# A recommendation tower on one core: a new order of TensorE's work behind the table lookups, weight loads in four parts, and the last feature transposes moved up

## The chip, the cores and the metric

One NeuronCore of a Trainium2 chip runs the whole kernel. The metric is the device time of one execution in microseconds (us); lower is better.

## The reference

For each of 512 samples, 27 rows of 128 numbers are looked up in 27 tables. All 351 pairwise dot products of the 27 rows, followed by 16 dense features, go through three layers:

```python
e = jnp.stack([tbl_0[ids[:, 0]], ..., tbl_26[ids[:, 26]]], axis=1)   # 512 x 27 x 128
dot = jnp.einsum('bnd,bmd->bnm', e, e)                               # 27 x 27 per sample, lower triangle kept
h = jnp.concatenate([z, dense_ctx], axis=1)                          # 351 + 16
h = jnp.maximum(h @ W_top1 + b_top1, 0.0)                            # 512
h = jnp.maximum(h @ W_top2 + b_top2, 0.0)                            # 256
y = h @ W_top3
```

All numbers are fp32.

## The kernel before

The batch is four tiles (t = 0 to 3) of 128 samples. Rows of a table reach the array `cols` (128 partitions, one column for each sample and table) in one of two ways.

- **Gather.** 17 tables, in groups of 4, 4, 4, 4 and 1 (q = 5t + g numbers them), are gathered by GpSimd with one indirect DMA for each table and tile into `rows` (L340; the last tile L346). TensorE transposes a group into `psT` (`turn_group`, L368, 4 records; the last group by `turn_last_group`, L378), and ScalarE or VectorE copies it to `cols` (`keep_group`; who does it is set by `by_dve`). Two banks of `psT` take turns.
- **Lookup.** 10 small tables are multiplied by a one-hot matrix. The loads `small` and `spread` come over SP's queue; ScalarE rounds the table to a high part (`split_high`), VectorE makes the low part (`split_low`), both make the one-hot columns `hots`, and TensorE multiplies (`lookup`, L404, L408 and L409). The last two of these tables, numbers 8 and 9, are looked up in halves of the batch (`lookup_half`, L430 and L431, 16 records each), the second halves later, and so is the second half of the batch for the seventeenth gathered table (number 10 in this count, `ALSO`).

Behind the lookups, for each tile: `gram_products(t, a, b)` makes the 27x27 products of samples (L544; one step of g is four samples and 8 records, as each fp32 product leaves two records; 32 steps a tile, 1024 records in all). `turn_blocks` (VectorE, L684 and L686) transposes the whole tile's products when the last is done. `pack_pairs` (ScalarE, L840) and `pack_wrapped` (VectorE, L714) copy them to `feat`. `turn_feat` (TensorE, L443, 3 records) transposes the features to `psH`, `keep_feat` (VectorE, L721) copies them, `layer1(t, units)` has 6 records a unit (L453) and four units, `keep_h1` is ScalarE's ReLU (L849), `layer2` has 8 records a unit (L492) and two units, `keep_h2` is ScalarE's (L870), `layer3` has 4 records (L516).

Every engine runs its instructions in the order written. TensorE's order is one list in the source; what follows the first halves of the lookups is that list. SP's queue is a loop that loads ids and tables three to four lookups ahead, and then `load_weights()`.

Of the kernel before, what the change touches and what calls it, by code (L numbers as in the profile page):

```python
# [6 lines left out]
BATCH = 512  # L7
# [9 lines left out]
HALVED = 2  # L17
# [20 lines left out]
def dlrm_tower(nc, dense_ctx, ids, first_table_ids, last_ids, onehot_ids, smalls, table, starts, W1, b1, W2, b2, W3, out):  # L38
# [6 lines left out]
    P = 128  # L45
# [4 lines left out]
    EACH = P // QUADS  # L50
# [5 lines left out]
    ALSO = NHOT  # L56
    GROUPS = [list(range(f, min(f + GROUP, NGATHER))) for f in range(0, NGATHER, GROUP)]
    NG = len(GROUPS)
    RING = 3
# [4 lines left out]
    NFULL = NHOT - HALVED  # L64
# [16 lines left out]
    with ctx:  # L81
# [30 lines left out]
        w1 = sb("w1", [P, KC, H1])  # L112
# [39 lines left out]
        def ps_half(i, h):  # L152

            if i == ALSO:
                return psG[0][:, 0, 0:BATCH // 2]
            at = (i - NFULL) * BATCH // 2
            return (psH[:, :, :].rearrange("p u n -> p (u n)") if h else psA[:, :])[:, at:at + BATCH // 2]

# [82 lines left out]

            return rows_at[:, SIZES.index(CHUNKS[i]), c:c + 1]

        AFTER = [[0], [1], [2], [], [3, 4], [5], [6], [7]]

        def by_dve(q):

            return q in (12, 14, 15, 17, 19)

        def by_act(q):  # L250

# [16 lines left out]
        @block.sync  # L268
        def _(sp):
            sp.dma_start(idx[:, :, :], ids.rearrange("(t p) f -> p t f", p=P)).then_inc(ids_in, 16)  # L270

            def load_ids(i):
                sp.dma_start(spread[:, i % RING, :], onehot_ids[i:i + 1, :].partition_broadcast(P)
                             ).then_inc(spread_in[i % RING], 16)

            def load_small(i):
                sp.dma_start(small[:, i % SMALLS, 0:CHUNKS[i], :], smalls[:, FIRST[i]:FIRST[i + 1], :]
                             ).then_inc(small_in[i % SMALLS], 16)

            def load_weights():  # L280
                sp.dma_start(feat[:, :, PAIRS:PAIRS + DENSE],
                             dense_ctx.rearrange("(t p) f -> p t f", p=P)).then_inc(dense_in, 16)
                sp.dma_start(w1[:, 0:KC - 1, :],
                             W1[0:(KC - 1) * P, :].rearrange("(c p) n -> p c n", p=P)).then_inc(w1_in, 16)
                sp.dma_start(w1[0:KLAST - 1, KC - 1, :], W1[(KC - 1) * P:PAIRS + DENSE, :]).then_inc(w1_in, 16)
                sp.dma_start(w1[KLAST - 1:KLAST, KC - 1, :], b1).then_inc(w1_in, 16)
                sp.dma_start(w2[:, :, :], W2.rearrange("(c p) n -> p c n", p=P)).then_inc(w2_in, 16)
                sp.dma_start(w3[:, :], W3).then_inc(w2_in, 16)
                sp.dma_start(b2c[:, :], b2).then_inc(w2_in, 16)

            sp.dma_start(first_ids[:, :], first_table_ids).then_inc(first_ids_in, 16)
            sp.dma_start(small[:, 0, 0:FIRST_LOAD, :], smalls[:, 0:FIRST_LOAD, :]).then_inc(front_in, 16)
            load_small(1)
            sp.dma_start(small[:, 0, FIRST_LOAD:CHUNKS[0], :], smalls[:, FIRST_LOAD:CHUNKS[0], :]
                         ).then_inc(small_in[0], 16)
            load_ids(1)
            sp.dma_start(last_idx[:, :], last_ids).then_inc(last_ids_in, 16)
            for i in range(2, RING):
                load_ids(i)
                load_small(i)  # L300
            load_ids(RING)
            for i in range(RING, SMALLS):
                load_small(i)
            for i in range(RING, NHOT + 1):
                sp.wait_ge(hot_made_dve, MADE_DVE[i - RING + 1])
                sp.wait_ge(hot_made_act, MADE_ACT[i - RING + 1])
                if i > RING:
                    load_ids(i)
                if i + SMALLS - RING < NHOT + 1:
                    old = i - RING  # L310
                    if old in DIRECT:
                        sp.wait_ge(hot_used, FIRST[old + 1])
                    else:
                        sp.wait_ge(low_made, SPLITS.index(old) + 1)
                    load_small(i + SMALLS - RING)
            load_weights()
            sp.wait_ge(y_kept, TILES)
            sp.dma_start(out, y[0:1, :]).then_inc(y_out, 16)
            sp.wait_ge(y_out, 16)
# [31 lines left out]
        def _(pe):  # L351
# [61 lines left out]
            def lookup_half(i, h):  # L413

                n = CHUNKS[i]
                s = SPLITS.index(i) % RING
                pe.wait_ge(low_made, SPLITS.index(i) + 1)
                if i == ALSO:
                    pe.wait_ge(blocks_turned, 2)
                for c in range(n):  # L420
                    if i == ALSO and c < BY_DVE[i]:
                        pe.wait_ge(also_made_dve, c + 1)
                    elif i == ALSO:
                        pe.wait_ge(also_made_act, c - BY_DVE[i] + 1)
                    elif c < BY_DVE[i]:
                        pe.wait_ge(half_made_dve, (h * HALVED + i - NFULL) * BY_DVE[i] + c + 1)
                    else:
                        pe.wait_ge(half_made_act, (h * HALVED + i - NFULL) * BY_ACT[i] + c - BY_DVE[i] + 1)
                    chosen = half_hot(i, c, h)[:, 0, 0:BATCH // 2]
                    nc.tensor.matmul(ps_half(i, h), high[:, s, c, :], chosen, start=(c == 0), stop=False)  # L430
                    last = nc.tensor.matmul(ps_half(i, h), low[:, s, c, :], chosen, start=False, stop=(c == n - 1))  # L431
                last.then_inc(also_looked if i == ALSO else half_looked, 1)
# [52 lines left out]
            def layer2(t, units):  # L485
                if t > 0:
                    pe.wait_ge(y_kept, t)
                for u in units:
                    for c in range(U1):
                        if u == 0 and c == 0:  # L490
# [70 lines left out]
                    turn_group(q // NG, q % NG)  # L561
            for i in range(NFULL, NHOT):
                lookup_half(i, 0)
            gram_products(0, 0, 8)
            turn_group(1, 3)
            gram_products(0, 8, 12)
            turn_group(1, 4)
            lookup_half(NFULL, 1)
            turn_group(2, 0)
            gram_products(0, 12, EACH)  # L570
            lookup_half(NFULL + 1, 1)
            gram_products(1, 0, 14)
            pe.wait_ge(pads_set, 1)
            pe.wait_ge(dense_in, 16)
            turn_feat(0)
            gram_products(1, 14, 20)
            pe.wait_ge(w1_in, 48)
            layer1(0, (0,))
            turn_group(2, 1)
            gram_products(1, 20, 26)  # L580
            layer1(0, (1,))
            gram_products(1, 26, EACH)
            layer1(0, (2, 3))
            lookup_half(ALSO, 1)
            turn_group(2, 2)
            pe.wait_ge(w2_in, 48)
            layer2(0, (0,))
            turn_feat(1)
            layer2(0, (1,))
            layer1(1, (0, 1))  # L590
            turn_group(2, 3)
            layer3(0)
            layer1(1, (2,))
            gram_products(2, 0, 6)
            layer1(1, (3,))
            gram_products(2, 6, 14)
            layer2(1, (0,))
            gram_products(2, 14, EACH)
            layer2(1, (1,))
            turn_group(3, 1)  # L600
            layer3(1)
            turn_feat(2)
            gram_products(3, 0, 8)
            layer1(2, (0, 1))
            turn_group(3, 2)
            layer1(2, (2, 3))
            gram_products(3, 8, 16)
            turn_group(3, 3)
            layer2(2, (0,))
            turn_last_group()  # L610
            gram_products(3, 16, 24)
            gram_products(3, 24, EACH)
            layer2(2, (1,))
            turn_last_feat(0)
            layer3(2)
            open_layer1((0, 1))
            turn_last_feat(1)
            turn_last_feat(2)
            open_layer1((2, 3))
            close_layer1()  # L620
            layer2_last()
            layer3(3)
# [47 lines left out]
        def _(dve):  # L670
# [145 lines left out]
            keep_y(0)  # L816
            turn_blocks(2)
            pack_wrapped(2)
            keep_y(1)
            keep_feat(2)  # L820
            keep_group(17)
            keep_front()
            turn_last_blocks()
            pack_wrapped(3)
# [7 lines left out]
        def _(act):  # L832
# [125 lines left out]
            keep_lookups(NFULL - 2, 2)  # L958
            make_half(NFULL, 1)
            keep_halves(0)  # L960
            make_half(NFULL + 1, 1)
            keep_group(8)
            keep_group(9)
            split_high(ALSO)
            keep_group(10)
            make_also()
            pack_pairs(0)
            keep_halves(1)
            keep_group(11)
            pack_pairs(1)  # L970
            keep_h1(0)
            keep_also()
            act.wait_ge(w2_in, 48)
            keep_h2(0, (0, 1))
            keep_group(13)
            keep_h1(1)
            keep_h2(1, (0, 1))
            pack_pairs(2)
            keep_group(16)
            keep_h1(2)  # L980
            keep_group(18)
            keep_h2(2, (0,))
            keep_back()
            pack_pairs(3)
# [57 lines left out]
```

## Time and profile before

| what | value |
|---|---|
| median of 3 runs | 108.19 us (108.06 to 108.29) |
| the profiled execution | 108.0 us |
| its span in the profile | 106.3 us |
| TensorE busy, records | 97.5 us (92%), 1502 |
| VectorE busy | 69.0 us (65%) |
| ScalarE busy | 58.7 us (55%) |
| GpSimd busy | 66.3 us (62%) |
| mean HBM rate | 135 GB/s |

The span is the profiler's window from the first to the last instruction; the 1.7 us between it and the execution's time lie around it. TensorE's busy time counts matmuls whose ends overlap the next, so times between two starts are what its work costs. An "idle before" in a row is put down to the latest event that the profile shows; "issue" means that it shows none.

### The profile page before, as it was taken

How to read it: one execution, taken by the hardware profiler on the slowest of the kernel's cores; microseconds unless marked ns; L12 is line 12 of the kernel's file. 1: busy time of each engine (PE TensorE's matmuls, PEld its weight loads, DVE VectorE, ACT ScalarE, POOL GpSimd, SP SyncE). 2: the span in 40 equal slices, each digit the busy share in tenths (PEclk: the TensorE clock that was granted, in tenths of full speed). 3: DMA queues.
4: the chain of work that ended last, by engine and by line, in shares of the span. 5: the costliest groups of instructions: out<-in, count | busy, mean ns of one | idle time of the engine just before them, and what ended most of it. 6: DMA issues, size and time to landing. Idle time of an engine off the chain costs nothing.

```text
span 106.3 us, 3496 instructions
## 1 busy us (share of the span) xinstructions
PE 97.5 (92%) x1502; PEld 76.8 (72%) x1502; DVE 69.0 (65%) x140; ACT 58.7 (55%) x91; POOL 66.3 (62%) x73
## 2 busy tenths in 40 slices
PE   4999999989999999999798698899999689999992
PEld 4664478868445888899586587699988469896980
DVE  3599999999999999999989442072110082217123
ACT  5297799998995999879865140132222050254210
POOL 2777777777777777787777777777777772000000
PEclk9999999999999999999999999999999999999999
DMA  1988958986851999799532212221112122000000
GB/s 22 278 234 326 374 123 299 293 300 126 298 161 49 229 321 273 223 204 322 135 92 54 57 49 56 56 69 54 54 51 56 49 49 56 6 0 6 6 0 1
DMA packets 7703, 14.37 MB, mean 135 GB/s; under 512 B 2934, under 2 KB 3446, under 8 KB 7688
## 3 DMA queue, kind: packets, MB, share of 16 engines
q1 hardware_dynamic: 5576, 9.82, 31.0%
q0 software_dynamic: 2112, 4.33, 14.7%
q8 instruction: 12, 0.20, 0.8%
q14 instruction: 3, 0.02, 0.1%
HBM read 14.14 MB, written 0.00 MB: 133 GB/s over the span
## 4 chain that ended last, share of the span: by engine, by line
PE 58%; POOL 18%; DMA 9%; issue 9%; DVE 2%; ACT 1%; DVEq 0%; ACTq 0%; POOLq 0%
POOL rows L340 18%; PE psG L544 10%; PE psH L453 9%; DMA rows<-table_dram,idx 7%; PE psG L404 6%; PE psG L409 5%; PE psG L408 5%; PE psT L368 5%; PE psA L492 5%; DMA idx<-ids_dram 2%; PE psA L516 2%; PE psG L504 1%; PE psH L443 1%; PE psH L430 1%; DVE featT L721 1%
## 5 line engine op out<-in xcount | busy, mean ns | idle before, releaser
L340 POOL DMA_INDIRECT rows<-table_dram,idx x50 | 50.4, 1008 | 16.5 <-issue 14.6
L759 DVE TENSOR_SCALAR hots<-spread,row_no 128x513 fp32r<-128x513 int32 x42 | 28.0, 733 | 0.0
L408 PE MATMUL psG<-hots,high 128*128 128x512 f32 x48 | 19.3, 403 | 0.0
L409 PE MATMUL psG<-hots,low 128*128 128x512 f32 x48 | 18.9, 394 | 0.0
L346 POOL DMA_INDIRECT rows<-table_dram,last_idx x16 | 15.1, 943 | 4.9 <-issue 4.9
L544 PE MATMUL psG<-cols 128*27 128x27 f32 x1024 | 13.6, 192 | 3.4 <-issue 3.0
L544 PEld LDWEIGHTS psG<-cols 128*27 128x27 f32 x1024 | 11.1, 104 | 6.5 <-issue 5.3
L404 PE MATMUL psG<-hots,small 128*128 128x512 f32 x32 | 15.0, 624 | 0.0
L835 ACT COPY cols<-psT 128x512 f32<-128x512 f32 (+1 forms) x15 | 8.3, 560 | 9.2 <-PE psT L368 9.0
L684 DVE STREAM_TRANSPOSE turned<-psG 128x864 f32<-128x864 f32 x3 | 3.2, 1083 | 13.5 <-PE psG L544 13.5
L404 PEld LDWEIGHTS psG<-hots,small 128*128 128x128 f32 x32 | 6.5, 206 | 7.3 <-issue 6.0
L744 DVE TENSOR_TENSOR low<-small,high 128x1024 fp32r<-128x1024 f32 x9 | 10.9, 1212 | 0.4 <-ACT high L878 0.4
L453 PE MATMUL psH<-featT,w 128*128 128x128 f32 (+1 forms) x72 | 10.3, 286 | 0.5 <-DVE featT L721 0.3
L368 PE MATMUL psT<-ident,rows 128*128 128x128 f32 x62 | 9.7, 277 | 0.8 <-DMA rows<-table_dram,idx 0.8
L409 PEld LDWEIGHTS psG<-hots,low 128*128 128x128 f32 x48 | 9.0, 188 | 1.9
L408 PEld LDWEIGHTS psG<-hots,high 128*128 128x128 f32 x48 | 9.0, 188 | 1.8
L892 ACT ACTIVATE hots<-spread,row_neg 128x513 fp32r<-128x513 int32 x14 | 9.4, 718 | 1.4 <-DMA spread<-onehot_ids_dram 0.7
L878 ACT CAST high<-small 128x1024 fp32r<-128x1024 f32 x9 | 9.5, 1057 | 0.8 <-DMA small<-smalls_dram 0.8
L368 PEld LDWEIGHTS psT<-ident,rows 128*128 128x128 f32 x62 | 7.3, 141 | 3.2 <-DMA rows<-table_dram,idx 1.5
L453 PEld LDWEIGHTS psH<-featT,w 128*128 128x128 f32 (+1 forms) x72 | 8.7, 190 | 1.2 <-issue 0.9
L775 DVE TENSOR_SCALAR hots<-spread,row_no 128x258 fp32r<-128x258 int32 x24 | 9.5, 472 | 0.0
L896 ACT ACTIVATE hots<-hots 128x1026 fp32r<-128x1026 f32 (+1 forms) x8 | 8.5, 1063 | 0.7
(99 smaller groups left out, 122.4 us busy)
## 6 DMA issues: line engine op xcount, KB each, us to landing
small<-smalls_dram SPq DMA_DIRECT2D x10, 512.0 KB, 5.5
spread<-onehot_ids_dram SPq DMA_DIRECT2D x10, 261.0 KB, 4.7
w<-w_dram SPq DMA_DIRECT2D x2, 512.0 KB, 6.1
rows<-table_dram,idx POOLq DMA_INDIRECT x50
small<-smalls_dram SPq DMA_DIRECT2D x2, 256.0 KB, 3.8
rows<-table_dram,last_idx POOLq DMA_INDIRECT x16, 2.5
w<-w_dram SPq DMA_DIRECT2D x1, 222.0 KB
idx<-ids_dram SPq DMA_DIRECT2D x1, 54.0 KB, 2.0
```

The costliest lines, as they stand in the source:

```text
L340: pool.indirect_dma_start(rows[:, t % ROW_TILES, s, :], None, table, bass.IndirectOffsetOnAxis(ap=idx[:, t, f:f + 1], axis=0), element_off ...
L346: pool.indirect_dma_start(rows[:, LAST % ROW_TILES, m, :], None, table, bass.IndirectOffsetOnAxis(ap=last_idx[:, m:m + 1], axis=0)).then_i ...
L368: last = nc.tensor.transpose(psT[q % 2][:, i, :], rows[:, t % ROW_TILES, f, :], ident[:, :])
L404: last = nc.tensor.matmul(ps_lookup(i), small[:, i % SMALLS, c, :], chosen.bitcast(fp32), start=(c == 0), stop=(c == n - 1))
L408: nc.tensor.matmul(ps_lookup(i), high[:, s, c, :], chosen, start=(c == 0), stop=False)
L409: last = nc.tensor.matmul(ps_lookup(i), low[:, s, c, :], chosen, start=False, stop=(c == n - 1))
L453: last = nc.tensor.matmul(h1_ps(t, u), w1[0:k, c, u * P:(u + 1) * P], featT[0:k, c, :], start=(c == 0), stop=(c == KC - 1))
L544: last = nc.tensor.matmul(gram_ps(t, g)[j * SLOT:j * SLOT + TABLES, :], cols[:, b, 0:TABLES], cols[:, b, 0:TABLES], start=True, stop=True)
L744: nc.vector.tensor_tensor(low[:, s % RING, 0:CHUNKS[i], :], small[:, i % SMALLS, 0:CHUNKS[i], :], high[:, s % RING, 0:CHUNKS[i], :].bitcas ...
L759: nc.vector.tensor_scalar(hot(i, c)[:, 0, 0:WIDE], ids_of(i), row_of(row_no, i, c), None, ALU.is_equal).then_inc(hot_made_dve, 1)
L775: nc.vector.tensor_scalar(half_hot(i, c, h)[:, 0, :], half_ids(i, h), row_of(row_no, i, c), None, ALU.is_equal).then_inc(half_made_dve, 1)
L878: nc.scalar.copy(high[:, s % RING, 0:CHUNKS[i], :], small[:, i % SMALLS, 0:CHUNKS[i], :]).then_inc(high_made, 1)
```

## The change

Three things change.

1. TensorE's list behind the lookups is reordered. Groups of products of 4 to 8 steps stand between half lookups and between single units of layer 1, where before up to 20 steps stood in a row. The third group of tile 1 (q = 7) is transposed behind the first half lookups, and not behind lookup 7. The half lookup of table 10 comes before tile 0's layers and goes to `psA`, not `psG[0]`. The two units of tile 0's layer 2 stand together in front of the transposes of tile 1's features.
2. The weights. W1's first two chunks are loaded inside SP's loop, in its rounds 5 and 7; the rest of W1, its bias, W3 and the dense features at the loop's end; W2 after the first half lookups are done.
3. At the end, the transposes of the last tile's features 1 and 2 stand in front of all four units of layer 1's first chunk, where they stood between the second and the third.

ScalarE's order follows (`keep_halves(1)`, `make_also`, `keep_also`, `keep_group(7)`, `keep_group(16)` and `keep_h1(0)` move), and the copy of group 17 goes from VectorE to ScalarE.

```diff
-                return psG[0][:, 0, 0:BATCH // 2]
+                return psA[:, 0:BATCH // 2]
...
-        AFTER = [[0], [1], [2], [], [3, 4], [5], [6], [7]]
+        AFTER = [[0], [1], [2], [], [3, 4], [5], [6], []]
...
-            return q in (12, 14, 15, 17, 19)
+            return q in (12, 14, 15, 19)
...
-                sp.dma_start(w1[:, 0:KC - 1, :],
-                             W1[0:(KC - 1) * P, :].rearrange("(c p) n -> p c n", p=P)).then_inc(w1_in, 16)
...
-                sp.dma_start(w2[:, :, :], W2.rearrange("(c p) n -> p c n", p=P)).then_inc(w2_in, 16)
...
+                if i in (RING + 2, RING + 4):
+                    load_w1((i - RING) // 2 - 1)
+            sp.wait_ge(hot_made_dve, MADE_DVE[NFULL])
             load_weights()
+            sp.wait_ge(half_looked, HALVED)
+            sp.dma_start(w2[:, :, :], W2.rearrange("(c p) n -> p c n", p=P)).then_inc(w2_in, 16)
...
-                    pe.wait_ge(blocks_turned, 2)
+                    pe.wait_ge(halves_kept, 1)
...
+                else:
+                    pe.wait_ge(also_kept, 1)
...
+            turn_group(1, 2)
             gram_products(0, 0, 8)
             turn_group(1, 3)
             gram_products(0, 8, 12)
             turn_group(1, 4)
             lookup_half(NFULL, 1)
+            gram_products(0, 12, 18)
+            lookup_half(NFULL + 1, 1)
+            gram_products(0, 18, 24)
             turn_group(2, 0)
-            gram_products(0, 12, EACH)
-            lookup_half(NFULL + 1, 1)
-            gram_products(1, 0, 14)
+            gram_products(0, 24, EACH)
+            gram_products(1, 0, 8)
+            lookup_half(ALSO, 1)
+            turn_group(2, 1)
             pe.wait_ge(pads_set, 1)
             pe.wait_ge(dense_in, 16)
             turn_feat(0)
-            gram_products(1, 14, 20)
-            pe.wait_ge(w1_in, 48)
+            gram_products(1, 8, 14)
+            pe.wait_ge(w1_in, 64)
             layer1(0, (0,))
-            turn_group(2, 1)
-            gram_products(1, 20, 26)
+            gram_products(1, 14, 18)
             layer1(0, (1,))
+            gram_products(1, 18, 22)
+            layer1(0, (2,))
+            gram_products(1, 22, 26)
+            layer1(0, (3,))
             gram_products(1, 26, EACH)
-            layer1(0, (2, 3))
-            lookup_half(ALSO, 1)
             turn_group(2, 2)
             pe.wait_ge(w2_in, 48)
-            layer2(0, (0,))
+            layer2(0, (0, 1))
             turn_feat(1)
-            layer2(0, (1,))
-            layer1(1, (0, 1))
             turn_group(2, 3)
             layer3(0)
+            layer1(1, (0,))
+            gram_products(2, 0, 4)
+            layer1(1, (1,))
+            gram_products(2, 4, 8)
             layer1(1, (2,))
-            gram_products(2, 0, 6)
+            gram_products(2, 8, 12)
             layer1(1, (3,))
-            gram_products(2, 6, 14)
+            gram_products(2, 12, 18)
+            turn_group(3, 1)
+            gram_products(2, 18, 24)
             layer2(1, (0,))
-            gram_products(2, 14, EACH)
+            gram_products(2, 24, 28)
             layer2(1, (1,))
-            turn_group(3, 1)
+            gram_products(2, 28, EACH)
+            gram_products(3, 0, 8)
+            turn_group(3, 2)
             layer3(1)
             turn_feat(2)
-            gram_products(3, 0, 8)
+            gram_products(3, 8, 16)
             layer1(2, (0, 1))
-            turn_group(3, 2)
+            turn_group(3, 3)
             layer1(2, (2, 3))
-            gram_products(3, 8, 16)
-            turn_group(3, 3)
+            gram_products(3, 16, 22)
             layer2(2, (0,))
             turn_last_group()
-            gram_products(3, 16, 24)
+            gram_products(3, 22, 24)
             gram_products(3, 24, EACH)
...
-            open_layer1((0, 1))
             turn_last_feat(1)
             turn_last_feat(2)
-            open_layer1((2, 3))
+            open_layer1((0, 1, 2, 3))
```

## Rows read from the trace of the kernel before

**Rows 1.** TensorE from 51 to 73 us: start, us, what, idle before.

```profile
51.69 0.73 PE L544 MATMUL psG<-cols 128*27 128x27 f32 x64 [0.73 <-issue]
...
56.13 0.66 PE L368 MATMUL psT<-ident,rows 128*128 128x128 f32 x4 [0.51 <-DMA rows<-table_dram,idx]
56.72 1.95 PE L544 MATMUL psG<-cols 128*27 128x27 f32 x142
59.73 0.32 PE L544 MATMUL psG<-cols 128*27 128x27 f32 x18 [1.06 <-issue]
...
66.23 0.73 PE L544 MATMUL psG<-cols 128*27 128x27 f32 x47
67.29 0.21 PE L544 MATMUL psG<-cols 128*27 128x27 f32 x1 [0.33 <-issue]
67.43 0.94 PE L453 MATMUL psH<-featT,w 128*128 128x128 f32 x6
68.29 0.76 PE L544 MATMUL psG<-cols 128*27 128x27 f32 x48
68.98 1.60 PE L453 MATMUL psH<-featT,w 128*128 128x128 f32 x12
70.34 0.36 PE L430 MATMUL psG<-hots,high 128*128 128x256 f32 x1
...
72.35 0.60 PE L368 MATMUL psT<-ident,rows 128*128 128x128 f32 x4
```

**Rows 2.** TensorE from 84 to 97 us, same columns.

```profile
84.50 0.36 PE L544 MATMUL psG<-cols 128*27 128x27 f32 x22 [0.92 <-issue]
...
85.79 0.60 PE L368 MATMUL psT<-ident,rows 128*128 128x128 f32 x4
86.67 0.60 PE L516 MATMUL psA<-h,w 128*1 128x128 f32 x4 [0.28 <-ACT h L870]
...
94.33 0.63 PE L378 MATMUL psT<-ident,rows 128*128 128x128 f32 x4
94.89 1.35 PE L544 MATMUL psG<-cols 128*27 128x27 f32 x128
96.17 1.16 PE L492 MATMUL psH<-h,w 128*128 128x128 f32 x8
```

**Rows 3.** TensorE's weight loads, from 91 to 99 us.

```profile
91.27 0.85 PEld L453 LDWEIGHTS psH<-featT,w 112*128 112x128 f32 x7 [0.30 <-issue]
...
98.37 0.52 PEld L470 LDWEIGHTS psT<-featT,w 128*128 128x128 f32 x4 [0.23 <-ACT featT L862]
```

**Rows 4.** DMA queues over the span: queue, packets, MB, share of 16 engines.

```profile
q8 instruction: 12, 0.20, 0.8%
```

**Rows 5.** The same from 57.0 to 57.2 us, then from 88.4 to 88.6 us.

```profile
q8 instruction: 1, 0.02, 43.6%
...
q8 instruction: 1, 0.02, 43.1%
```

**Rows 6.** VectorE from 69 to 72 us.

```profile
69.41 1.08 DVE L684 STREAM_TRANSPOSE turned<-psG 128x864 f32<-128x864 f32 x1 [4.60 <-PE psG L544]
70.41 0.57 DVE L686 STREAM_TRANSPOSE turned<-psG 128x416 f32<-128x416 f32 x1
71.02 0.48 DVE L714 COPY feat<-turned 128x169 f32<-128x169 f32 x1
```

**Rows 7.** ScalarE, two copies that TensorE waits for.

```profile
50.99 0.60 ACT L940 COPY cols<-psA 128x512 f32<-128x512 f32 x1 [0.32 <-PE psA L431]
...
95.00 0.37 ACT L857 COPY cols<-psT 128x256 f32<-128x256 f32 x1
```

**Rows 8.** A gather (POOL), SP's issue before the new load, and TensorE behind them.

```profile
18.22 0.94 POOL L340 DMA_INDIRECT rows<-table_dram,idx  x1 [0.30 <-issue]
...
19.21 0.43 SPq L277 DMA_DIRECT2D small<-smalls_dram  x1
...
22.58 0.66 PE L368 MATMUL psT<-ident,rows 128*128 128x128 f32 x4 [0.33 <-DMA rows<-table_dram,idx]
```

**Rows 9.** GpSimd's last gather.

```profile
87.40 0.94 POOL L346 DMA_INDIRECT rows<-table_dram,last_idx  x1 [0.30 <-issue]
```

More of the change, by code:

```diff
@@ L278, in load_small, with load_w1 @@
                              ).then_inc(small_in[i % SMALLS], 16)
+            def load_w1(c):
+                sp.dma_start(w1[:, c, :], W1[c * P:(c + 1) * P, :]).then_inc(w1_in, 16)
             def load_weights():
@@ L818, in _ @@
             pack_wrapped(2)
+            keep_feat(2)
             keep_y(1)
-            keep_feat(2)
-            keep_group(17)
             keep_front()
@@ L960, in _ @@
             keep_halves(0)
+            keep_group(7)
             make_half(NFULL + 1, 1)
@@ L964, in _ @@
             split_high(ALSO)
+            keep_halves(1)
+            make_also()
             keep_group(10)
-            make_also()
             pack_pairs(0)
-            keep_halves(1)
+            keep_also()
             keep_group(11)
+            keep_h1(0)
             pack_pairs(1)
-            keep_h1(0)
-            keep_also()
             act.wait_ge(w2_in, 48)
@@ L976, in _ @@
             keep_h1(1)
+            keep_group(16)
             keep_h2(1, (0, 1))
             pack_pairs(2)
-            keep_group(16)
+            keep_group(17)
+            keep_group(18)
             keep_h1(2)
-            keep_group(18)
             keep_h2(2, (0,))
```

## The prediction

> **What bounds the kernel now.** I read the page first: TensorE is busy for 92% of the span. Then the chain that ended last, which gives its first half mostly to GpSimd's gathers and TensorE, and from the transposes at 56.13 us [rows 1] on almost only TensorE. So from there to the end the kernel is TensorE's list plus the gaps in it, and I went through TensorE's timeline from 46 us on for every gap. The reader sees four kinds [rows 1 to 3]: one of 0.73 us at 51.69 that ends just behind ScalarE's copy of the first half lookups (50.99 + 0.60 us [rows 7]); one of 0.51 us on a gather at 56.13; short ones on ScalarE or VectorE; and four that the profile gives to "issue", 1.06 us at 59.73, 0.33 at 67.29, 0.92 at 84.50 and 0.30 at 91.27. The last four are 2.6 us, and no wait in the source stands at their places: three are inside a row of products.
>
> **What the issue gaps are.** I counted TensorE's records in the order of the source. From the first gap to the second there are 254, from there to the third 380, from there to the fourth 126: two, three and one times 127. The page counts 12 transfers of 0.20 MB on the instruction queue [rows 4], one for about 125 of the 1502 records. I looked for them in narrow windows of the DMA view: one starts within 57.0 to 57.2 us and takes 43.6% of 16 engines for 0.2 us, so 1.4 us of one engine, and 59.73 comes 2.6 us behind it; one starts at 88.4 to 88.6 and 91.27 comes 2.8 us behind [rows 5]. So the instructions come in blocks of about 127 records, and a block that is used up before the next has come costs the rest. A block of products alone takes 127 x 13.7 ns (1.95 us / 142 [rows 1]) = 1.75 us; it began at about 56.9 (15 records into the 142) and the next was there at 59.73, 2.8 us later. In 59.73 to 67.29, two blocks went by with a gap only at the end: 3.8 us each. I take 2.8 to 3.9 us as what a block must last.
>
> The Trainium skill ("Runtime: NRT & Kernel Launch", section on instruction fetch mechanics) says the same of the size, 16 KiB blocks of 256 instructions fetched while the current one executes, but it calls the fetch hidden because instructions are dispatched more slowly than it fills. The trace disagrees for products, where a block goes in 1.75 us. By the page these gaps would be something else and would stay; that is rival D.
>
> **Stage A, 51.69 to 72.35 us (20.66 us).** All work of this stretch is in the new one too: the rest of tile 0's products, tile 1's, three half lookups, tile 0's layer 1. It ends in the new order with the last product of tile 1. Its start does not move: the transposes of group 7 leave their place behind lookup 7 and fill part of the 0.73 us gap, but the first half lookups run at VectorE's pace of one-hot columns by 50 us and end as before, and the copy at 50.99 follows them. Removed:
> - the wait for the gather, 0.51: `turn_group(2, 0)` comes some 3 us later, behind another half lookup, and the gather is there;
> - the 1.06 gap;
> - 0.51 at the second gap (48 records took 67.43 - 66.23 = 1.20 us, where 48 others took 68.98 - 68.29 = 0.69 [rows 1]).
>
> Added: four single units of layer 1 for two singles and a pair. A single before products costs 68.29 - 67.43 = 0.86, a pair 70.34 - 68.98 = 1.36, so 4 x 0.86 - (2 x 0.86 + 1.36) = 0.36; and about 0.04 for a half lookup before products. Products between them I price as now, 0.69 for 48, 0.44 to 0.46 for 32. The wait for the copied features of tile 0, 0.27 now, I leave as it is (the same 48 products stand before it). Sum: -2.08 + 0.40 = **-1.68 us**.
>
> **Stage B, to the end of tile 3's products (96.17 us).** Removed: 0.92, 0.30, and 0.43 before layer 3 of tile 1 (four transposes from 85.79 to 86.67 = 0.88 for 0.45 of work [rows 2]). Layer 1 of tile 1 becomes four singles too: +0.36. Four waits come or grow, because less work now stands behind the last product of a tile or in front of its user:
> - `turn_feat(1)`: VectorE starts 69.41 - 68.98 = 0.43 behind the last product and is done at 71.50 [rows 6], 2.5 us in all. Behind it stand a group of transposes (0.45) and 16 records of layer 2 (1.8). Wait 0.3.
> - `turn_feat(2)`: the same 2.5 us against 64 products (0.66 to 0.88), transposes 0.45 and layer 3's 0.5. Wait 0.75.
> - `layer2(2, (0,))`: ScalarE's ReLU of 512 columns, 0.60 like its copy [rows 7], and 0.2 to 0.3 to and fro, against 48 products, 0.66. Wait 0.2.
> - `gram_products(3, 24, 32)` needs ScalarE's copy of the last half group, done at 95.37, 1.04 behind 94.33 [rows 2, 7]; before it stand 0.56 of transposes and now 16 products, 0.2, where 64 stood. With a signal of 0.1, wait 0.35.
>
> Sum: -1.65 + 0.36 + 1.60 = **+0.31 us**.
>
> **The end.** With features 1 and 2 turned first, the 0.23 us of the weight load on ScalarE's copy at 98.37 [rows 3] is covered, but VectorE's packing of that stretch ends no earlier. Between 0 and 0.2; I take **-0.1**.
>
> **Loads.** Nothing. W1 is first used one unit of layer 1 and 48 products before 67.43, W2 behind 72.35 [rows 1], and W2 is asked for when the first half lookups end, some 20 us earlier. GpSimd is not moved: its last gather starts at 87.40 [rows 9] and lands some 2.5 to 3 us later; the new order wants it at about 93. If that slack of 2 us were gone it would be the bound. ScalarE's moved steps lie in its idle time; each is ready before its reader by at least 0.3 us in my walk.
>
> **Sum.** -1.68 + 0.31 - 0.10 = -1.47: 108.0 - 1.47 = 106.53 for the profiled execution, and the runs' median stands 0.19 above it: **106.7 us**.
>
> **The rivals.**
> - A, the forecast: the issue gaps go, waits on VectorE and ScalarE come. Its own range 106.1 to 107.3. Chance 0.50.
> - B, products get cheaper when other work stands between them. For it: the 128 at 94.89 take 1.28 us, 10 ns each, and the 64 at 51.69 some 0.66 [rows 1, 2]. Against: 48 behind a single unit of layer 1 take 0.69. If all 832 other records of products went at 10.3 ns and not at 13.7, 2.8 us less, of which the waits for VectorE and ScalarE take back about half: 106.7 - 1.3 = 105.4. Chance 0.20.
> - C, a late block. The new blocks last, by my count, 3.8 us (110 products 1.5, transposes 0.5, 14 records of layer 2 1.8) to 4.3 us: above 2.8 to 3.9, but not by much. For it: from 84.50 to 91.27, one block came 6.8 us after the one before [rows 2, 3], since its transfer began only at 88.4 [rows 5]. If one of the new blocks is as late, it costs 6.8 - 3.8 = 3.0 us: 109.7, slower. It decides from 1.5 us on, that is from a block that takes 5.3 us. Chance 0.09. Against: it happened once in twelve. A milder form, 0.1 us at each of ten blocks, gives 107.7: chance 0.08.
> - D, the gaps are not of the instructions' coming and stay: 1.06, 0.51, 0.92 and 0.30 come back, 2.8, and would cover some 0.7 of the new waits: 106.7 + 2.1 = 108.8. Slower. For it only the missing mechanism; against it the distances of 127. Chance 0.05.
> - E, W1's first part delays a gather. It goes out behind the issue at 19.21, while the gather of 18.22 is under way, which is late already: TensorE waits 0.33 us for it until 22.58 [rows 8]. One more us there would be half eaten by the slack of the first half lookups (0.3 at VectorE's pace and 0.36 of the moved transposes): +0.3 to +0.6, 107.1. Chance 0.04.
> - F, the new waits swallow it all (each of the four 0.35 more): 108.1. Chance 0.04.
>
> **Range and chances.** A measurement of this kernel tells 0.2% (0.2 us) from no change. Faster: A, B, E and the milder C, less a margin at A's and C's edges: 0.80. Same: F and the edges: 0.06. Slower: severe C, D and part of F: 0.14. The range takes in B on the one side and the milder C on the other: 105.3 to 107.9.
>
> **What the profile after would show.** Right: no "issue" gap over 0.3 us on TensorE behind 52 us; instruction transfers about 4 us apart; TensorE begins the transposes of group (2, 2) at about 70.7; waits of 0.3 and 0.75 us in front of the second and third `turn_feat`; the last L544 ends near 94.9. Wrong: an issue gap of a us at a new place (C), gaps as large as before (D), 32 products behind a unit of layer 1 in 0.35 us (B), a longer wait at 22.6 us (E).

## The result, and the profile after

The changed kernel takes 106.66 us (median of four timed executions, 106.35 to 109.51) against 108.22 us before. The ratio is 0.9844, with a 95% interval of 0.9807 to 0.9880: about 1.6% or 1.7 us less. The forecast was 106.7. Executions that are over 1.5% above the fastest of their kernel, two of six here (109.51 and 108.87 us), are left out of every ratio, but the median of 106.66 has the first of them in it: the other four took 106.35 to 106.97. The profile that came with the result is of the execution of 109.51 us, so the profile read first is of a later, usual execution of the same kernel (106.5 us, span 104.8; label e4 below). Its first line of the page, and TensorE's timeline where rows 1 to 3 stood, with start, length, what, and idle before:

```profile
PE 98.6 (94%) x1502; PEld 77.2 (74%) x1502; DVE 68.2 (65%) x139; ACT 59.1 (56%) x92; POOL 66.6 (64%) x73
```

```profile
51.81 0.73 PE L551 MATMUL psG<-cols 128*27 128x27 f32 x64 [0.30 <-issue]
...
55.61 0.34 PE L551 MATMUL psG<-cols 128*27 128x27 f32 x19
56.64 0.41 PE L551 MATMUL psG<-cols 128*27 128x27 f32 x29 [0.68 <-issue]
...
69.04 0.42 PE L551 MATMUL psG<-cols 128*27 128x27 f32 x32
69.39 0.94 PE L458 MATMUL psH<-featT,w 128*128 128x128 f32 x6
70.25 0.77 PE L551 MATMUL psG<-cols 128*27 128x27 f32 x48
70.96 0.66 PE L373 MATMUL psT<-ident,rows 128*128 128x128 f32 x4
71.45 1.95 PE L499 MATMUL psA<-h,w 128*128 128x128 f32 x16
73.30 0.52 PE L448 MATMUL psH<-ident,feat 128*128 128x128 f32 x3
...
85.55 0.60 PE L523 MATMUL psA<-h,w 128*1 128x128 f32 x4
86.42 0.52 PE L448 MATMUL psH<-ident,feat 128*128 128x128 f32 x3 [0.27 <-issue]
...
91.00 0.60 PE L551 MATMUL psG<-cols 128*27 128x27 f32 x48
91.93 1.13 PE L499 MATMUL psA<-h,w 128*128 128x128 f32 x8 [0.33 <-ACT h L865]
92.90 0.60 PE L383 MATMUL psT<-ident,rows 128*128 128x128 f32 x4
93.43 0.31 PE L551 MATMUL psG<-cols 128*27 128x27 f32 x16
94.05 0.73 PE L551 MATMUL psG<-cols 128*27 128x27 f32 x64 [0.31 <-ACT cols L873]
94.71 1.16 PE L499 MATMUL psH<-h,w 128*128 128x128 f32 x8
```

The gaps of 1.06, 0.33, 0.92 and 0.30 us [rows 1 to 3] are gone, and so is the wait for the gather at 56.13. Three waits stand before layer 2, the last products and the third feature transposes, as forecast. What was not forecast is a gap of 0.68 us at 56.64, inside a group of 48 products; the prediction's sign of being right, no such gap over 0.3 us, failed here. Stage A takes 70.96 - 51.81 = 19.15 us where it took 20.66, stage B 94.71 - 70.96 = 23.75 where it took 23.82.

The profile of the execution of 109.51 us shows something else, early in the lookups (timeline, then stretches of 2 us with busy time of TensorE, weight loads, VectorE, ScalarE and GpSimd, the granted clock, and DMA):

```profile
24.43 0.92 PE L373 MATMUL psT<-ident,rows 128*128 128x128 f32 x4 [2.32 <-DMA rows<-table_dram,idx]
```

```profile
22.00:24.00 2.00, 0.11 (x1) 0.00 (x0) 2.00 (x4) 1.06 (x1) 1.39 (x2) 1.00 0.79 244
24.00:26.00 2.00, 1.57 (x6) 1.38 (x7) 2.00 (x4) 0.61 (x2) 1.44 (x2) 0.67 0.89 314
26.00:28.00 2.00, 2.00 (x6) 1.61 (x5) 2.00 (x4) 0.92 (x1) 1.65 (x2) 0.50 0.87 318
```

The transposes that waited 0.33 us for the gather of 18.22 [rows 8] waited 2.32 us here, TensorE stood still, and then its granted clock was 0.67 and 0.50 in the two stretches behind the wait: in all some 3.3 of these 4 us at the lower of its two levels, 1.2 GHz. The span was 107.8.

### The profile page after: what moved, and what is told of

The parts are those of the page before. It is cut to its first block, busy times and chain, and to the rows that moved or that the text cites. A ratio compares the mean times of both kernels' runs of the same rounds, so it can differ in the third digit from the quotient of the medians.

```text
span 107.8 us, 3498 instructions
## 1 busy us (share of the span) xinstructions
PE 98.7 (92%) x1502; PEld 77.8 (72%) x1502; DVE 68.4 (63%) x139; ACT 59.0 (55%) x92; POOL 67.5 (63%) x73
## 4 chain that ended last, share of the span: by engine, by line
PE 69%; POOL 11%; DMA 8%; issue 6%; ACT 2%; DVE 2%; ACTq 0%; DVEq 0%
POOL rows L345 11%; PE psG L551 10%; PE psH L458 9%; PE psG L413 8%; PE psG L414 7%; PE psT L373 7%; PE psG L409 6%; DMA rows<-table_dram,idx 6%; PE psA L499 5%; PE psA L435 3%; PE psA L436 3%; DMA idx<-ids_dram 2%; PE psH L435 2%; PE psH L436 2%; PE psA L523 2%
## 5 line engine op out<-in xcount | busy, mean ns | idle before, releaser
L345 POOL DMA_INDIRECT rows<-table_dram,idx x50 | 51.6, 1033 | 16.8 <-issue 14.6
L413 PE MATMUL psG<-hots,high 128*128 128x512 f32 x48 | 20.3, 423 | 0.0
L414 PE MATMUL psG<-hots,low 128*128 128x512 f32 x48 | 19.6, 409 | 0.0
L414 PEld LDWEIGHTS psG<-hots,low 128*128 128x128 f32 x48 | 9.6, 200 | 2.0
L413 PEld LDWEIGHTS psG<-hots,high 128*128 128x128 f32 x48 | 9.6, 200 | 2.0
```

The lines of the kernel that those rows point to most:

```text
L345: pool.indirect_dma_start(rows[:, t % ROW_TILES, s, :], None, table, bass.IndirectOffsetOnAxis(ap=idx[:, t, f:f + 1], axis=0), element_off ...
L413: nc.tensor.matmul(ps_lookup(i), high[:, s, c, :], chosen, start=(c == 0), stop=False)
L414: last = nc.tensor.matmul(ps_lookup(i), low[:, s, c, :], chosen, start=False, stop=(c == n - 1))
```

## The experiments

Twelve runs of nine kernels followed. Kernels that ran together share the executions of the kernel before. These spread more than at first, for instance 106.88 to 109.82 us over 20 of them, so a few tenths between two kernels are read from profiles. A profile has a limit too: it shows one execution, and two of the same kernel, e1 and e1b below, differ by 1.5 us.

**The parts alone.** e1 is the changed kernel with the loads of the kernel before (and TensorE waits for the number of loads that belongs to them):

```diff
-                if i in (RING + 2, RING + 4):
-                    load_w1((i - RING) // 2 - 1)
-            sp.wait_ge(hot_made_dve, MADE_DVE[NFULL])
             load_weights()      # with W1 and W2 in it, as before
-            sp.wait_ge(half_looked, HALVED)
-            sp.dma_start(w2[:, :, :], ...)
```

e2 is the kernel before with these lines added, e3 the kernel before with the last transposes moved, e4 the changed kernel once more.

> The changed kernel with the loads of the kernel before: all of W1 and W2 in one go behind SP's loop. If the loads are worth nothing, as the prediction has it, and only put a gather at risk: 106.3 to 106.7 us, the first wait for a gather (group 2 of tile 0, near 22.6 us) 0.3 to 0.5 us, and no execution above 107.2. If the spread loads gave part of the gain (rival): 107.2 or more. The issue gap that the changed kernel shows at 59.4 us stays, 0.5 to 0.9 us, if it comes from the instructions' blocks; it goes, if it comes from W2's load.

> The kernel before with the spread weight loads alone. By my account of the sum: 108.2 in most executions. If W1's first part behind SP's fifth round delays the gather of 18.2 us, some executions are 1.5 to 3 us longer, with a wait of 2 us or more before the transposes at 22.6 us and TensorE's granted clock down behind it. If the longer executions of the changed kernel have another cause, none here is above 108.6.

> The kernel before with only the last feature transposes in front of all of layer 1's first chunk. Prediction: 0 to 0.2 us less, 108.1. If VectorE's packing is the later one, TensorE waits for it in front of feature 1 for 0.1 us or more and nothing is gained, or up to 0.2 us is lost.

> The changed kernel once more, for its profile and for how often an execution is long. 106.4 to 106.7 in most executions; about one in three near 109 if the late gather is a matter of chance at each execution. A profile without the late gather shows TensorE's products beginning near 51.7 us and the last L551 ending near 94.9.

| kernel | median, range, us | ratio to before |
|---|---|---|
| e1, order only | 105.18, 105.11 to 106.70 | 0.9742 [0.9690, 0.9794] |
| e2, loads only | 108.77, 107.75 to 109.21 | 1.0071 [1.0032, 1.0110] |
| e3, last transposes only | 107.22, 106.85 to 108.53 | 0.9918 [0.9886, 0.9950] |
| e4, changed | 106.38, 106.34 to 106.50 | 0.9833 [0.9792, 0.9873] |

The expectation for the loads was wrong: they cost. With the new order they cost 106.38 - 105.18 = 1.2 us. With the old one it is 0.7%, from this one comparison alone. e2 has no execution that stands 1.5 us above the others and e4 none near 109, so the late gather of 2.32 us was not seen again.

e3 was suspicious: 0.8% for a move that its profile puts at 0.04 us (layer 3 of tile 2 to the last layer 2, 97.99 to 101.63, against 97.85 to 101.53 before). It was run again:

> The kernel before with only the last transposes moved, once more on another call. Its profile showed the end (from layer 3 of tile 2 to the last layer 2) at 3.64 us against 3.68. So 0.0 to 0.1 us less than before is expected, ratio 0.999; the 0.9918 of the first time would be chance in this chip's spread. If the ratio is 0.992 again, the move is worth 0.8 us and my reading of the trace misses it.

This time the ratio is 1.0017 [0.9982, 1.0053]. The move is worth nothing that can be measured. The first interval was too narrow, and as e2's 0.7% is a difference of the same size that was measured once, it isn't firm either.

**Which load costs.** e7 takes only the wait in front of W2's load away; e8 puts W1's two chunks behind SP's loop and leaves W2 held back; e1b repeats e1.

> The changed kernel with W2's load no longer held back until the first half lookups are done; W1's two parts stay in SP's loop. Theory: W2's 512 KB, moved at 51 to 54 us, delayed an instruction transfer (54.0 us, where the kernel with the old loads has it at 52.6), which is the gap of 0.68 us in the middle of tile 0's products; it goes here, and the time falls by 0.5 to 0.8 us to 105.6 to 105.9. Rival, W1's parts cost it all: 106.3 and the gap stays.

> The changed kernel with W1's two chunks behind SP's loop, W2 held back as in the change. Theory: the gap of 0.7 us in tile 0's products stays, no execution waits 2 us for the gather of 18.2 us, and what W1's first part costs in usual executions, some 0.5 us, is gone: 105.8. Rival, W2 alone is at fault: 106.3.

> The new order with the old loads once more, for its spread and a profile of a usual execution: 105.1 to 105.3 in most. If it is 1.2 us below the changed kernel again, the spread loads cost 1.2 us. Its profile should show no issue gap over 0.3 us behind 51 us, and no 0.6 us wait for the single gather near 54 us.

Measured: e7 106.35 (105.23 to 106.83, ratio 0.9814), e8 106.65 (106.38 to 107.67, ratio 0.9884), e1b 105.25 (105.14 to 107.41, ratio 0.9760 [0.9695, 0.9825]). Going back on one half of the spread loading alone doesn't bring back the 105.2 reliably: each of the two halves by itself leaves the median at 106.3 or more, so their costs don't simply add up. The gap inside the 48 products goes with W2. In e8, where W2 is held back, it is there; in e7 the same 48 products stand in one piece:

```profile
57.50 0.41 PE L551 MATMUL psG<-cols 128*27 128x27 f32 x29 [0.93 <-issue]
```

```profile
56.10 0.69 PE L550 MATMUL psG<-cols 128*27 128x27 f32 x48
```

All profiles of the new order agree: 0.68 (e4), 0.93 (e8) and 0.76 us (the execution of 109.51 us) with W2 held back, no gap there in the five without (e1, e1b, e7, e9, e9b). Why, the DMA view shows. First the loads' queue in 53 to 54 us and the instruction transfer in 54.0 to 54.2 us of e4, where W2 goes out at about 51; then the loads in 53 to 54 us and the same transfer in 52.6 to 52.8 us of e1b (packets, MB, share of 16 engines):

```profile
q1 hardware_dynamic: 338, 0.35, 98.6%
...
q8 instruction: 1, 0.02, 29.0%
```

```profile
q1 hardware_dynamic: 45, 0.05, 16.7%
...
q8 instruction: 1, 0.02, 47.9%
```

TensorE begins this stretch at 51.8 in both. With W2 on the engines the block of instructions starts 1.4 us later, and the products go on 2.5 us behind it, at 56.64; without it, it is there in time. How an engine chooses between the two queues, no run shows. What W1's first part costs is not settled: e7's profile has a 0.34 us wait for a gather near 54 us and its times are scattered, but e1's profile (of an execution of 106.70 us), with no early W1, has one of 0.63 there too.

**Are the gaps a matter of the instruction count?** e5 and e6 edit the kernel before:

```diff
+            gram_products(0, 0, 5)          # e5: 40 records more
             gram_products(0, 0, 8)
...
-            gram_products(0, 12, EACH)      # e6
-            lookup_half(NFULL + 1, 1)
+            gram_products(0, 12, 20)
+            lookup_half(NFULL + 1, 1)
+            gram_products(0, 20, EACH)
```

> The kernel before with 40 records more in front of tile 0's products: the first five steps are done twice, with the same result. If the issue gaps stand at fixed counts of instructions, each gap comes 40 records earlier in the work: in the row of 160 products behind 102 and not 142; in the row of 48 (tile 1's 20 to 26) behind 7 and not 47; in the row of 144 of tile 2 behind 82 and not 122. If they depend on the work or the time instead (rival), they stay at 142, 47 and 122 or shift otherwise. Time about 0.5 us more.

> The kernel before with one move: the second half lookup of table 9 stands in the middle of tile 0's 20 steps and not behind them. By the theory of blocks of 127 records the gap of 1.06 us at record 142 shrinks to 0 to 0.3, and since tile 0's last 12 steps and tile 1's 14 now stand in one row, a gap of 0.7 to 1.2 us comes about 93 records into tile 1's products: the time stays within 0.3 us. Rival, a long row of products by itself stalls, wherever it is: also a gap, but some 140 records into the new row of 208, which is record 44 of tile 1.

e6 took 107.89 (ratio 0.9999 [0.9952, 1.0045]). Its profile:

```profile
59.30 2.92 PE L544 MATMUL psG<-cols 128*27 128x27 f32 x190
63.32 0.35 PE L544 MATMUL psG<-cols 128*27 128x27 f32 x18 [1.10 <-issue]
```

The gap left record 142 of tile 0's row and stands behind record 190 - 96 = 94 of tile 1's row; 93 was expected, and the rival's 44 is out. e5 (one execution, 110.17 us, where 0.5 us above the kernel before was expected):

```profile
53.65 0.41 PE L544 MATMUL psG<-cols 128*27 128x27 f32 x28
55.64 0.24 PE L544 MATMUL psG<-cols 128*27 128x27 f32 x4 [1.58 <-issue]
...
83.36 1.12 PE L544 MATMUL psG<-cols 128*27 128x27 f32 x81
84.94 0.77 PE L544 MATMUL psG<-cols 128*27 128x27 f32 x63 [0.47 <-issue]
...
95.31 1.32 PE L544 MATMUL psG<-cols 128*27 128x27 f32 x125
98.17 0.24 PE L544 MATMUL psG<-cols 128*27 128x27 f32 x3 [1.54 <-issue]
```

The last gap moved from 122 to 81, where 82 was expected. The two expected at 102 and 7 were absent: a new one of 1.58 us stood one block ahead of the first, where the added products had made that block almost pure products, and the work after it ran at the lower clock (granted 0.57 from 56 to 60 us), so the next block lasted longer. For the one expected at 7 this is no reason, as the clock is back at 1.00 there; its absence stays open. There is another new gap, of 1.54 us, that the expectation had not listed: it stands behind record 125 of tile 3's last 128 products, where the count gives 127. In the kernel before this place lay in layer 2 and had no gap; the 40 records moved it into a row of products. The place goes by the count of instructions. Whether a gap opens there goes by how long the block before it lasts, as far as these profiles show, and, as W2's load shows, by how soon the transfer starts; no run tests the first alone.

**The waits of stage B.** e9 is e1 with two moves (ScalarE's copy for the last products goes in front of its ReLU of layer 2 with them), e9b the same kernel again:

```diff
             layer3(1)
+            turn_group(3, 3)
             turn_feat(2)
             gram_products(3, 8, 16)
-            layer1(2, (0, 1))
-            turn_group(3, 3)
-            layer1(2, (2, 3))
-            gram_products(3, 16, 22)
-            layer2(2, (0,))
+            layer1(2, (0, 1, 2, 3))
             turn_last_group()
-            gram_products(3, 22, 24)
+            gram_products(3, 16, 24)
+            layer2(2, (0,))
             gram_products(3, 24, EACH)
...
+            keep_back()
             keep_h2(2, (0,))
-            keep_back()
```

> The new order with the old loads and two moves: the fourth group of tile 3 is transposed in front of tile 2's feature transposes, and the last group and 64 products stand between layer 1 and layer 2 of tile 2. If the waits of 0.35, 0.39 and 0.45 us before the feature transposes, layer 2 and the last products are what the new order lost to VectorE and ScalarE, they go: 1.0 to 1.2 us less than the new order with old loads, 104.0 to 104.2. Rival: the last gather, which starts at about 87.4 us, lands after the place that wants it at about 91, and half of it is lost: 104.6 or more.

> The same kernel as e9_filled_waits, for a profile of a usual execution (105.0; the first profile was of one of 106.15). Its traced waits are gone, yet it is only 0.1 to 0.2 us below the new order with old loads, where 0.8 was to be had. If the last gather is now the bound, the profile shows TensorE waiting 0.3 to 0.7 us for a DMA in front of the last group's transposes near 90.5 us. If it shows no such wait, the loss is elsewhere and stays open.

e9 took 105.10 (104.93 to 106.15, ratio 0.9738 [0.9681, 0.9794]), e9b 105.33 (ratio 0.9777 [0.9700, 0.9853]). First e1b, then e9b, and last one row of e1:

```profile
84.27 0.60 PE L518 MATMUL psA<-h,w 128*1 128x128 f32 x4
...
90.66 1.13 PE L494 MATMUL psA<-h,w 128*128 128x128 f32 x8 [0.33 <-ACT h L860]
...
93.43 1.16 PE L494 MATMUL psH<-h,w 128*128 128x128 f32 x8
```

```profile
53.63 0.33 PE L368 MATMUL psT<-ident,rows 128*128 128x128 f32 x1 [0.27 <-DMA rows<-table_dram,idx]
...
85.48 0.60 PE L518 MATMUL psA<-h,w 128*1 128x128 f32 x4
...
87.73 2.94 PE L453 MATMUL psH<-featT,w 128*128 128x128 f32 x24
90.52 0.60 PE L378 MATMUL psT<-ident,rows 128*128 128x128 f32 x4
...
93.47 1.16 PE L494 MATMUL psH<-h,w 128*128 128x128 f32 x8
```

```profile
85.76 0.60 PE L518 MATMUL psA<-h,w 128*1 128x128 f32 x4
```

From layer 3 of tile 1 to the end of the products it takes 93.47 - 85.48 = 7.99 us instead of 93.43 - 84.27 = 9.16: 1.17 less, all that was expected, and no wait for the last gather at 90.52. Yet the profiled execution comes to this place 1.2 us later than e1b's, over work that is the same in both; the wait of 0.27 us for a gather at 53.63 is a part. e1, the same kernel as e1b, comes to it even later in its profile, at 85.76, so the work ahead varies by 1.5 us between executions. The rival (the last gather) is out for this profile; what makes the stretch ahead longer, and why e9's usual executions have all lost what stage B gained, stays open. e9 has the lowest time of all, but it is not clearly faster than e1.

## Why the prediction was right, point by point

The time was right (106.7 against 106.66) and so was the direction, but the agreement in size is partly luck: the order was worth 1.3 us more than forecast, and the loads, priced at nothing, took 1.2 of it back. Against the usual executions of the changed kernel (106.38 in e4) the forecast is 0.3 us too high.

- **The issue gaps.** Right, in cause and in place: e6 put one within one record of where a count of 127 said, and the gap in e4 stands 127 records ahead, in the order of the source, of where the gap of 59.73 stood before. The Trainium skill ("Runtime: NRT & Kernel Launch", section on instruction fetch mechanics) has blocks of 16 KiB and 256 instructions; the 12 transfers of 0.20 MB and the distance of 127 records, each a weight load and a matmul, agree. Its statement that fetching is hidden does not hold here. Rival D is out.
- **Stage A**, forecast -1.68. With the old loads it takes 69.91 - 51.77 = 18.14 in e1b: -2.52.

```profile
51.77 0.73 PE L546 MATMUL psG<-cols 128*27 128x27 f32 x64 [0.30 <-issue]
...
69.37 0.61 PE L546 MATMUL psG<-cols 128*27 128x27 f32 x48
69.91 0.66 PE L368 MATMUL psT<-ident,rows 128*128 128x128 f32 x4
```

  The excess is in the price of products between other work: 32 records behind a unit of layer 1 take 69.39 - 69.04 = 0.35 us in e4, not 0.44 to 0.46, and 48 take 69.91 - 69.37 = 0.54 in e1b, not 0.69. That is rival B's mechanism, and the term was mis-sized. These are numbers of a usual execution: in e1's profile, of 106.70 us, the same stage takes 19.17. A single unit of layer 1 is 70.25 - 69.39 = 0.86, as priced. In e4 the new gap of 0.68 and slower products (the last 48 take 70.96 - 70.25 = 0.71) give 1.0 back: -1.51.
- **Stage B**, forecast +0.31. In e4 -0.07, in e1b 93.43 - 69.91 = 23.52, -0.30. The four waits, read as start to start less the work: `turn_feat(1)` 0.05 instead of 0.3, `turn_feat(2)` 86.42 - 85.55 - 0.52 = 0.35 instead of 0.75, layer 2 of tile 2 91.93 - 91.00 - 0.54 = 0.39 instead of 0.2, the last products 94.05 - 93.43 - 0.17 = 0.45 instead of 0.35: 1.24 against 1.60. Their places were right, so rival F is out, and e9 took three of them away.
- **The end**, forecast -0.1: 100.02 - 96.39 = 3.63 in e4 against 3.68, -0.05.
- **The loads**, forecast nothing: the step that failed. I asked whether W1 and W2 came in time for their users, and they do. I didn't ask what else the engines carry then: with W2's 512 KB under way an instruction block came late (0.68 us), and the whole of the spread loading cost 1.2 us. Where the rest of the 1.2 lies is open.
- **Rival C** (a late block) came true in kind: one block was late, not by chance as I had it but with W2, and it cost 0.68 us. That is neither the 3.0 us of the severe form nor the 0.1 us at each of ten blocks of the mild one. **Rival E** (the gather of 18.22 made late) was seen once and larger, 2.32 us in the execution of 109.51 us. That W1's first part is its cause is not shown: neither e2 nor e4 has such a wait, and e9 and e9b, without the early W1, wait 0.50 and 0.42 us at that place.

So what was forecast as -1.47 came as -1.6: an order of -2.8 and loads of +1.2.

## What to carry to other kernels

Count instructions where an engine runs short ones in a row: on this kernel every 127 TensorE records needed a new block, 2.3 to 2.9 us from the start of its transfer to its use where TensorE had to wait, and short matmuls mixed with long ones hid it where a pure row did not. A load that is early enough for its user can still be in the way of gathers and of instruction blocks, so look at what it shares the engines with, and time the parts of a change alone even if the sum fits. Repeat the measurement of a surprising small ratio before you believe it, and profile a kernel more than once before you explain a difference between two profiles.

## What the runs showed of the hardware

A gap can cost more than its length. Three profiles show the granted clock below 1.00, and each has TensorE idle right before: 2.32 us in the changed kernel's execution of 109.51 us, 1.58 us in e5, and 1.29 us in e3b, where the instruction gap of the kernel before came out longer than its usual 1.06. Timeline and stretches of e3b:

```profile
59.74 0.32 PE L544 MATMUL psG<-cols 128*27 128x27 f32 x18 [1.29 <-issue]
...
66.30 0.91 PE L453 MATMUL psH<-featT,w 128*128 128x128 f32 x6 [0.28 <-issue]
...
85.50 0.36 PE L544 MATMUL psG<-cols 128*27 128x27 f32 x22 [1.33 <-issue]
```

```profile
56.00:60.00 4.00, 2.54 (x165) 2.03 (x164) 2.60 (x7) 2.03 (x4) 2.88 (x4) 1.00 0.23 53
60.00:62.00 2.00, 2.00 (x20) 2.00 (x12) 1.83 (x3) 0.53 (x1) 1.70 (x2) 0.66 0.25 72
62.00:66.00 4.00, 3.87 (x170) 3.23 (x168) 0.64 (x2) 0.60 (x1) 2.97 (x4) 0.74 0.20 50
84.00:86.00 2.00, 0.67 (x37) 0.53 (x31) 0.06 (x1) 0.00 (x0) 1.56 (x2) 1.00 0.25 68
86.00:88.00 2.00, 1.72 (x16) 1.40 (x15) 1.97 (x3) 1.01 (x4) 1.53 (x2) 1.00 0.20 55
```

The length of the idle time alone doesn't decide it. Gaps of 1.06 [rows 1] and 1.10 us (e6) left the clock at 1.00, but so did the 1.33 us at 85.50 in e3b, and the 1.54 us at 98.17 in e5, where the granted clock is 1.00 from 98 to 104 us. What else decides, these runs don't show.

What it costs, e3b shows against the kernel before, where the same unit of layer 1 starts like this:

```profile
64.95 0.91 PE L453 MATMUL psH<-featT,w 128*128 128x128 f32 x6 [0.27 <-DVE featT L721]
```

From the gap's end to this unit it takes 64.95 - 59.73 = 5.22 us there and 66.30 - 59.74 = 6.56 in e3b. So a gap that costs 1.1 us in one execution costs 1.29 + 1.34, about 2.6 us, in another, which would account for a part of the spread of the kernel before; how large a part, these profiles can't say.
